# Second layer of a graph attention kernel: loops unrolled, row ends moved to GpSimd, part of the sign work moved to VectorE

### What is the reference?

```python
h = relu(layernorm(x))
Wh = h @ W
e = leaky_relu((Wh @ a1)[:, None] + (Wh @ a2)[None, :], slope)
e = where(adj > 0, e, -1e12)
x = x + elu(softmax(e, axis=1) @ Wh)
```

### What does the change do?

The instructions of the second layer's supers 1 to 7 are written out one after another instead of in a loop, on ScalarE, and, for the narrow form of the values, on TensorE and VectorE. GpSimd computes the row ends in twelve operations, each waiting for the one before it, apart from a reciprocal, which VectorE computes after the second group of the next super (GpSimd's reads and writes of `ends` begin when all eight banks are read). VectorE waits for the row ends of a super before it reads the banks of the next one. ScalarE takes the exponential after group 6 instead of group 5. In the supers 1 to 7 the last block of each of the groups 2 to 7 is compared by VectorE (1,024 elements, float32 in, 8 bit out), so ScalarE writes 58 sign blocks for a super instead of 64. VectorE splits both pieces of a group by two ANDs and then two XORs, rather than AND, XOR, AND, XOR. In the opening, the unpacking of the first group stands earlier, and the sum over the nodes for the mean row and its broadcast stand later on TensorE, in another bank.

```diff
+COMPARED = (2, 3, 4, 5, 6, 7)
...
+        minus_d = scale_c_lo
...
+        def opens(S):
+            return isinstance(S, int) and S == 0
+
+        def by_vector(S, g):
+            return not opens(S) and g in COMPARED
+
+        def signed_count(S, g, blocks):
+            if opens(S):
+                return GB * g + blocks
+            here = GB - 1 if by_vector(S, g) else GB
+            gone = sum(by_vector(S, h) for h in range(g))
+            return (GB * SWEEP - len(COMPARED)) * S + len(COMPARED) + GB * g - gone + min(blocks, here)
+
+        def compared_count(S, g):
+            return len(COMPARED) * S - len(COMPARED) + COMPARED.index(g) + 1
...
+            def finish_rows(S):
+                total8, x8, t8 = ends[:, :, 0, :], ends[:, :, 1, 0:F], ends[:, :, 0, 0:F]
+                den = ends[:, :, 0, F]
+                empty, full, inv = [ends_small[:, i, :] for i in range(3)]
+                steps = [ENDS_STEPS * S]
+
+                def then(ins):
+                    ins.then_inc(ends_step, 1)
+                    steps[0] += 1
+                    pool.wait_ge(ends_step, steps[0])
+
+                def spread(v, n):
+                    return v.unsqueeze(2).to_broadcast([P, ROWS, n])
+
+                pool.wait_ge(bank_read, ROWS * (S + 1))
+                for w, scale in ((0, scale_a), (1, scale_c)):
+                    then(nc.gpsimd.tensor_tensor(ends[:, :, w, :], ends[:, :, w, :],
+                                                 spread(scale[:, S * ROWS:(S + 1) * ROWS], C1), ALU.mult))
+                then(nc.gpsimd.tensor_tensor(total8, total8, ends[:, :, 1, :], ALU.add))
+                then(nc.gpsimd.tensor_scalar(empty, den, 0.0, None, ALU.is_equal))
+                then(nc.gpsimd.tensor_tensor(full, den, empty, ALU.add))
+                pool.wait_ge(inv_made, S + 1)
+                then(nc.gpsimd.tensor_tensor(x8, t8, spread(inv, F), ALU.mult))
+                then(nc.gpsimd.tensor_tensor(t8, mean_wh[:].unsqueeze(1).to_broadcast([P, ROWS, F]),
+                                             spread(empty, F), ALU.mult))
+                then(nc.gpsimd.tensor_tensor(x8, x8, t8, ALU.add))
+                nc.gpsimd.tensor_scalar(t8, x8, 0.0, None, ALU.min).then_inc(ends_neg, 1)
+                then(nc.gpsimd.tensor_scalar(x8, x8, 0.0, -1.0, ALU.max, ALU.add))
+                pool.wait_ge(rows_loaded, 16 * (S + 1))
+                then(nc.gpsimd.tensor_tensor(rows_io, x8, rows_io, ALU.add))
+                pool.wait_ge(ends_exp, S + 1)
+                nc.gpsimd.tensor_tensor(rows_io, t8, rows_io, ALU.add).then_inc(ends_ready, 1)
+
+            pool.wait_ge(mean_read, 1)
+            for S in range(SUPERS):
+                finish_rows(S)
...
                         slab = shallow_slab(S, g).bitcast(I8)
-                        for b in range(GB):
+                        for b in range(GB - 1 if by_vector(S, g) else GB):
...
-                    with act.Fori(1, SUPERS) as S:
+                    for S in range(1, SUPERS):
                         for g in range(SWEEP):
                             group_signs(S, g)
-                            if g == 5:
+                            if g == 6:
                                 ends_of(S - 1)
...
+                def sum_nodes(to):
+                    pe.wait_ge(inv_ready, 1 + 2 * l)
+                    for b in range(BLOCKS):
+                        mm = pe.matmul(to, inv_std[:, b:b + 1], xs[:, b, :], start=(b == 0),
+                                       stop=(b == BLOCKS - 1))
+                    mm.then_inc(mean_summed, 1)
+
+                if l == 0:
+                    sum_nodes(acc[1][0:1, 0:F])
...
+                                    elif r == ROWS - 2:
+                                        pe.wait_ge(mean_row_ready, 2)
+                                        pe.matmul(turn[1][:, 0:F], ones[0:1, :], mean_row[0:1, :], start=True,
+                                                  stop=True).then_inc(mean_done, 1)
...
                     def run(narrow):
-                        pe.wait_ge(mean_row_ready, 2)
-                        pe.matmul(turn[1][:, 0:F], ones[0:1, :], mean_row[0:1, :], start=True, stop=True
-                                  ).then_inc(mean_done, 1)
+                        sum_nodes(turn[1][0:1, 0:F])
                         for g in range(SWEEP):
                             group(0, g, narrow)
+                        if narrow:
+                            for S in range(1, SUPERS):
+                                for g in range(SWEEP):
+                                    group(S, g, True)
+                            return
                         with pe.Fori(1, SUPERS) as S:
                             for g in range(SWEEP):
-                                group(S, g, narrow)
+                                group(S, g, False)
...
+                    if l == 1 and g == 13:
+                        dve.wait_ge(turned, GROUPS + TILES // 8)
+                        unpack_group(0, 0)
...
+                    def split_pieces(S, g, p0, p1):
+                        size = GB // pieces_of(S, g)
+
+                        def halves(p):
+                            return [slab[:, p * size:(p + 1) * size, :].rearrange("p b c -> p (b c)").bitcast(U16)
+                                    for slab in (shallow_slab(S, g), steep_slabs[g % 2])]
+
+                        for p in range(p0, p1):
+                            shallow, steep = halves(p)
+                            if p == 0:
+                                dve.wait_ge(unpacked, SWEEP * S + g + 1)
+                            if p == pieces_of(S, g) - 1 and by_vector(S, g):
+                                dve.wait_ge(block_compared, compared_count(S, g))
+                            dve.wait_ge(block_signed, signed_count(S, g, (p + 1) * size))
+                            dve.nop(nofuse=True)
+                            nc.vector.tensor_tensor(shallow, shallow, steep, ALU.bitwise_and
+                                                    ).then_inc(shallow_made, 1)
+                        for p in range(p0, p1):
+                            shallow, steep = halves(p)
+                            dve.wait_ge(shallow_made, piece_count(S, g, p))
+                            dve.nop(nofuse=True)
+                            nc.vector.tensor_tensor(steep, steep, shallow, ALU.bitwise_xor).then_inc(steep_made, 1)
+
...
+                    def compare_last_block(S, g):
+                        dve.wait_ge(group_used, SWEEP * S + g - 3)
...
+                        nc.vector.tensor_scalar(shallow_slab(S, g).bitcast(U8)[:, GB - 1, :],
+                                                thresholds[:, bass.ds(S * ROWS * P, ROWS * P)],
+                                                minus_d[:, (g + 1) * GB - 1:(g + 1) * GB], 64.0,
+                                                ALU.is_lt, ALU.mult).then_inc(block_compared, 1)
 
                     def prepare(S, g):
+                        if by_vector(S, g):
+                            compare_last_block(S, g)
                         unpack_group(S, g)
-                        for p in range(pieces_of(S, g)):
-                            split_piece(S, g, p)
+                        if pieces_of(S, g) == 2:
+                            split_pieces(S, g, 0, 2)
+                        else:
+                            for p in range(pieces_of(S, g)):
+                                split_pieces(S, g, p, p + 1)
...
                     def read_banks(S, narrow):
+                        if not opens(S):
+                            dve.wait_ge(ends_ready, S)
                         read_low(S, 0, narrow)
                         for r in range(ROWS):
                             if r + 1 < ROWS:
                                 read_low(S, r + 1, narrow)
                             read_high(S, r, narrow)
-                        dve.wait_ge(bank_read, ROWS * S + ROWS)
...
-                    def finish_rows(S, stage):
...
                         dve.wait_ge(values_ready[1], VALUE_PARTS + 1)
                         dve.nop(nofuse=True)
                         nc.vector.tensor_copy(opening[:, WIDE_PARTS * C1:], shallow_values[:, 0].rearrange(
                             "p t c -> p (t c)")).then_inc(opening_ready, 1)
+                        split_pieces(0, 0, 0, 1)
                         dve.wait_ge(mean_summed, 2)
-                        nc.vector.tensor_scalar(mean_row[:], acc[1][0:1, 0:F], 1.0 / N, None, ALU.mult
+                        nc.vector.tensor_scalar(mean_row[:], turn[1][0:1, 0:F], 1.0 / N, None, ALU.mult
                                                 ).then_inc(mean_row_ready, 1)
-                        split_piece(0, 0, 0)
+                        split_pieces(0, 0, 1, 2)
                         dve.wait_ge(mean_done, 2)
                         nc.vector.tensor_copy(mean_wh[:], turn[1][:, 0:F]).then_inc(mean_read, 1)
```

(107 more changed lines are left out.)

### Where does the old version spend its time?

The page is one execution under the profiler, slowest core; times in us unless marked ns, Lnnn a source line. Parts: engine busy times, 40 slices in busy tenths (PEclk is TensorE's granted clock), DMA queues, the critical chain, the costliest instruction groups (busy, mean ns, idle before and its releaser), DMA issues.

```text
span 1396.7 us, 65459 instructions
## 1 busy us (share of the span) xinstructions
PE 1279.6 (92%) x25186; PEld 1257.9 (90%) x25186; DVE 1196.7 (86%) x3432; ACT 1192.2 (85%) x1316; POOL 413.2 (30%) x775
## 2 busy tenths in 40 slices
PE   8599999999999999999998778788889898989896
PEld 7599999999999999999998668788888898888896
DVE  3978888898889888988987788898988888888887
ACT  4688888888888888888884397999999999999993
POOL 2145555655665556555653000000000000000000
PEclk9699999999999999999999789999999999999998
DMA  8779999999999999999994210000000000000001
GB/s 187 188 130 195 201 191 205 204 200 196 208 200 202 197 202 201 202 201 200 202 193 110 62 71 2 10 6 15 2 18 2 19 2 19 2 19 2 19 2 25
DMA packets 115027, 157.56 MB, mean 113 GB/s; under 512 B 45952, under 2 KB 46336, under 8 KB 114880
## 3 DMA queue, kind: packets, MB, share of 16 engines
q0 software_dynamic: 74224, 136.09, 53.9%
q1 hardware_dynamic: 40080, 17.38, 5.0%
q10 hardware_dynamic: 576, 2.10, 0.4%
HBM read 285.48 MB, written 4.26 MB: 207 GB/s over the span
## 4 chain that ended last, share of the span: by engine, by line
PE 59%; ACT 15%; DVE 15%; issue 9%; DVEq 1%; DMA 0%; SPq 0%; POOL 0%; ACTq 0%; POOLq 0%
PE acc_steep L826 18%; PE acc_shallow L826 17%; PE pack L812 14%; ACT adj_in L484 8%; ACT work L484 7%; DVE adj_in L1115 4%; DVE adj_in L1102 2%; PE pack L761 2%; PE turn L761 2%; PE feat L761 2%; DVE work L1115 1%; PE feat L711 1%; DVE adj_in L1118 1%; PE acc_shallow L761 1%; PE acc_steep L761 1%
## 5 line engine op out<-in xcount | busy, mean ns | idle before, releaser
L530 ACT ACTIVATE sign<-thresholds,s_row 128x2048 bf16<-128x2048 f32 x256 | 512.3, 2001 | 39.4 <-PE pack L812 38.6
L364 POOL DMA_DIRECT2D adj_in<-in_adj x512 | 291.0, 571 | 153.6 <-PE pack L812 92.7
L826 PE MATMUL acc_steep<-steep_values,work 128*128 128x130 f16 x4096 | 285.0, 222 | 6.5 <-DVE work L1386 5.0
L826 PE MATMUL acc_shallow<-shallow_values,work 128*128 128x130 f16 x4096 | 281.2, 220 | 1.8 <-issue 1.7
L812 PE MATMUL pack<-powers,adj_in 128*128 128x8 bf16 x4096 | 265.5, 166 | 12.3 <-issue 9.4
L812 PE MATMUL pack<-powers,sign 128*128 128x8 bf16 x4096 | 264.5, 166 | 0.0
L484 ACT ACTIVATE adj_in<-thresholds,s_row 128x1024 int8 (+1 forms) x248 | 259.5, 1135 | 4.0 <-PE turn L761 4.0
L812 PEld LDWEIGHTS pack<-powers,adj_in 128*128 128x128 bf16 x4096 | 247.0, 96 | 11.0 <-issue 11.0
L484 ACT ACTIVATE work<-thresholds,s_row 128x1024 int8 (+1 forms) x240 | 251.0, 1135 | 3.9 <-issue 3.9
L826 PEld LDWEIGHTS acc_steep<-steep_values,work 128*128 128x128 fp8e4 x4096 | 244.1, 98 | 8.6 <-issue 5.7
L826 PEld LDWEIGHTS acc_shallow<-shallow_values,work 128*128 128x128 fp8e4 x4096 | 241.9, 97 | 2.0 <-issue 1.9
(11 more groups left out here) (258 smaller groups left out, 2030.0 us busy)
## 6 DMA issues: line engine op xcount, KB each, us to landing
adj_in<-in_adj POOLq DMA_DIRECT2D x512, 256.0 KB, 7.4
thresholds<-threshold SPq DMA_DIRECT2D x16, 512.0 KB, 7.6
packed_adj<-in_x_turned ACTq DMA_DIRECT2D x4, 512.0 KB, 6.1
x_in<-in_x SPq DMA_DIRECT2D x64, 32.0 KB, 5.2
x_after_layer<-x_out SPq DMA_DIRECT2D x64, 32.0 KB, 4.3
sign<-x_after_layer SPq DMA_DIRECT2D x8, 256.0 KB, 2.9
out_x<-sign SPq DMA_DIRECT2D x8, 256.0 KB, 3.2
adj_in<-x_after_layer POOLq DMA_DIRECT2D x2, 512.0 KB, 7.6
```

The source lines that it names most:

```text
L364: pool.dma_start(adj_in[:, slot, :], adj[rows_of_k, c * CHUNK:(c + 1) * CHUNK]).then_inc(adj_loaded[slot], 16)
L530: nc.scalar.activation(sign[:, slot:slot + 2, :].rearrange("p a b -> p (a b)"), thresholds[:, c * CHUNK:(c + 2) * CHUNK], ACT.Sign, bias=s ...
L826: mm = pe.matmul(acc[w][:, 0:values.shape[2] * C1], work[:, w, b, :], values[:, b, :, :].rearrange("p t c -> p (t c)"), start=(b == 0), st ...
```

### How long did it take before?

| | before |
|---|---|
| time, median of three runs | 1398.75 us (1397.59 to 1399.9) |
| the profiled execution | 1398.37 us, span 1396.7 us |
| busy share of the span: TensorE / VectorE / ScalarE / GpSimd | 92% / 86% / 85% / 30% |
| busy in 1115 to 1180 us (second layer): TensorE / VectorE / ScalarE / GpSimd | 58.48 / 56.31 / 61.78 / 0.00 us of 65 |
| granted TensorE clock, whole span / 1115 to 1180 us | 0.959 / 0.98 of full speed |

### Did it help?

New time over old: 0.997, so close to no change.

| | before | after |
|---|---|---|
| median of 20 runs, us | 1398.63 (1395.1 to 1403.99) | 1394.9 (1389.48 to 1399.2) |
| ratio to before, 95% interval | 1 | 0.997 (0.9957 to 0.9983) |
| the profiled execution / its span, us | 1398.37 / 1396.7 | 1396.15 / 1394.4 |
| granted TensorE clock, whole span | 0.959 | 0.958 |

The change makes the kernel 0.3% faster, some 4 us of the 40 that were forecast. The supers are shorter, but by half of what was forecast. From the first read of the banks (L1133 before, L1227 after) of one super to that of the next, supers 2 to 6 take 70.4 us before and 67.5 us after on average; the last one, from the end of the bank reads ahead of it to the end of its own, takes 65.0 and 65.9 us. The end of the program behind the last bank read grows from 10.8 to 17.4 us.

What follows compares the result with a forecast made beforehand. The prediction took ScalarE to bound the kernel before, and VectorE and TensorE in turn the new 64.5 us super. Supers -41 us, opening -3 and last row ends +4 sum to -40 us: 1359 us, between 1336 and 1384.

Steps and rivals of the forecast that it cites:

- VectorE gives up the row ends and is as busy as before: Second-layer super: VectorE loses row ends (estimated 6 us), takes six compares (at most 7.1 us), staying about equally busy.
- The strongest way to the other side: Supers: GpSimd and VectorE disturb each other, VectorE waits for late row ends; super 71 us, about 1407 us; slower 0.08.
- ScalarE sets the pace: Second layer before: 64 sign blocks, 66.9 us, plus 3.1 us waiting for row ends, make 70.0 of 70.4 us.
- shrinking gaps: VectorE in a super: its own gaps shrink when both pieces of a group are split together; no separate size given.
- TensorE has 63.3 us of its own, 3.7 us of them waits for the banks, which stay: Second-layer super: TensorE's own time is about 63.3 us, including 3.7 us of bank waits expected to remain.
- Six blocks fewer leave ScalarE 60.7 us: Second-layer super: ScalarE writes 58 sign blocks instead of 64, at 1.046 us each, leaving 60.7 us.
- 5.9 us less in each of the last seven supers: Second layer: a super falls from 70.4 to 64.5 us in each of the last seven, -41 us together.
- The opening and the tail: Opening, with unpacking and sum of nodes moved: about -3 us; last row ends, exposed on GpSimd: about +4 us.

### Why the prediction missed: the row ends slow VectorE from GpSimd, and VectorE was the pace

The forecast was 1359 us, with 64.5 us for a super of eight row tiles instead of 70.4; the kernel took 1394.9 us, 0.997 of before (0.9957 to 0.9983), and a super 67.5 us. The main cause of this small outcome is that moving the row ends to GpSimd, meant as relief for VectorE, takes away most of what the rest of the change gains. With the row ends put back on VectorE, and the rest of the change kept, the kernel took 1375.03 us, ratio 0.9826 (0.9799 to 0.9854); the move costs 19.9 us. Of these, 6.6 us are the longer end of the program behind the last bank read, where GpSimd is simply slower than VectorE; some 11 us are longer supers.

- **VectorE gives up the row ends and is as busy as before.** This step failed. VectorE gave up some 6 us and took six compares of 0.75 us (they were put at up to 1.18), but was then busy 65.73 us of a super of 67.69; with GpSimd's operations cut to 3 or 4 columns and all of VectorE's instructions kept, it was busy 58.17 us. The difference, 7.6 us a super, is what GpSimd costs VectorE at the least: more than the row ends that it took over. In that kernel a super took 60.9 us, the whole 1335.49 us (it leaves out most of the row ends, and its shorter tail is part of that).
- **How they slow each other** is seen in single instructions of the changed kernel. An unpacking instruction of 0.28 us that starts at 1243.60 us, while GpSimd multiplies from 1243.56 to 1244.63 us, lasts 1.17 us, until 1244.77; the next one, issued in the gap, takes 0.28 again. So eight instructions take 4.38 us instead of 1.7. The Trainium skill, page "SBUF — State Buffer", section "SBUF: two separate sides", says that the two engines share a pair of ports as an exclusive lock, held for a whole instruction by whichever starts first, a GpSimd operation or a VectorE instruction that works in a two-port mode or has two inputs in SBUF. The trace agrees for this pair: the 0.28 us instruction took 1.17 us and ended 0.14 us behind GpSimd's. It does not agree for GpSimd's minimum, which has one tensor as input: an unpacking instruction runs from 1257.86 to 1258.14 us, in its usual 0.28 us, while the minimum is recorded from 1257.05 to 1258.68 us; there the measurement decides, and VectorE is held for a part only.
- **The strongest way to the other side was this disturbance,** priced at 71 us a super and 1407 us. The disturbance came true, but not the wait that was named with it: in the supers VectorE never waited for GpSimd's row ends. The price lay between that and the forecast, 67.5 us a super. Its sign was already in the trace before: the first layer's GpSimd operation of 64 columns, 0.82 us on average, takes 0.37 us where VectorE is idle (at 767.65 us) and 0.85 us beside VectorE's instructions (at 120.85 us). It was kept out of the sum.
- **ScalarE sets the pace.** This step failed too. Before, ScalarE was busy 67.20 us of a super of 70.41, but waited for VectorE's row ends in the rest, and VectorE hardly waited for anyone: from 890 us on its waits for ScalarE add up to 5.8 us, 0.8 us a super (the main rows are below), and it waits for TensorE only at the last bank reads, 4.6 us. VectorE's own chain of dependent instructions set the 70.4 us. Taking the exponential one group later in the kernel before, which removes most of ScalarE's wait, changed nothing, ratio 1.0002 (0.9981 to 1.0024); ScalarE then only ran ahead, with 67 or 68 blocks a super in place of 64. Issuing two ANDs and then two XORs, which shortens VectorE's chain by 0.4 us a group, gave a super of 67.1 us and 0.9832 (0.9807 to 0.9858). This part of the change, which the forecast counted as shrinking gaps, carries the gain; of the instructions written out no gain beyond it is seen (with them, and neither GpSimd nor compares, 0.986, 0.9829 to 0.9892).

```profile
DVE adj_in L1102 <- issue: 22.5, 12, 2.1
...
DVE adj_in L1115 <- ACT adj_in L484: 2.2, 6, 1.2
DVE adj_in L1115 <- ACT work L484: 1.9, 10, 0.2
...
DVE work L1115 <- ACT work L484: 1.5, 8, 0.2
```

- **TensorE has 63.3 us of its own, 3.7 us of them waits for the banks, which stay.** This was misread. The 63.3 us match TensorE's busy time (63.09 us before) and hold no waits, and the waits did not stay: from 890 us on those for the bank reads fell from 25.9 to 1.4 us in the changed kernel. TensorE was no limit at 64.5 us either: with GpSimd's operations cut it was busy 60.53 us of a super, at a granted clock of 1.00 (0.98 before).
- **Six blocks fewer leave ScalarE 60.7 us.** The size was right, 60.88 us busy, but worth little here: VectorE bound the super, and without the compares the changed kernel took 1392.93 us, ratio 0.9935 (0.9912 to 0.9958). They count once VectorE is free: with GpSimd's operations cut, ScalarE was busy all of the 60.9 us.
- **5.9 us less in each of the last seven supers.** Six supers gained, 1.3 us in the first of them and 3.0 in the others on average; the last, which before already took 65.0 us, lost 0.9. In all 15 us, not 41.
- **The opening and the tail.** The opening was forecast 3 us shorter. From the first layer's first row end to the first bank read it took 814.4 us after and 812.2 before, so nothing was gained (812.9 to 817.6 in the other kernels with the new opening, 810.3 and 811.1 in the others with the old); the sum over the nodes now stands behind TensorE's branch and directly ahead of the first group (64 small products from 808.81 us, first group at 818.11 us), though VectorE has the group's first matrices ready at 812.65 us. The tail was forecast 4 us longer and is 6.6 us longer: GpSimd's twelve operations, with VectorE quiet, still take 12.8 us, VectorE's 6.7 before. The profiled execution of the changed kernel also came 4 us later to the first layer's first row end, a scatter that kernels with the same first layer show as well (81.4 to 86.4 us in the six others; 82.8 us before, 86.9 us here).

Left open: how the 19.9 us would fall if GpSimd's operations were placed where VectorE has instructions that do not collide; this was not tried.

### What carries over to other kernels?

Work moved from VectorE to GpSimd was not off VectorE's time here: operations that take GpSimd 12.8 us alone cost VectorE at least 7.6 us a super, and it had given away some 6 us. Before such a move, look in the trace before for a stretch where both engines work, and compare the same operation with and without the other engine beside it. To find the engine that sets the pace, ask which engine waits for no other, not which is busiest (here VectorE, 87% busy, and not ScalarE, 95% busy): dependent instructions leave small gaps, listed as "issue" or as waits for the engine itself, and these count as its work. When two chains of the same form are independent, put their first steps next to each other before anything larger is moved; here that alone was worth 3.3 us a super, 1.7% of the kernel.

### What did the runs show of the hardware?

- VectorE and GpSimd hold each other up, instruction by instruction: the 16-bit unpacking takes 0.28 us and at most 1.37 where GpSimd works, the ANDs and XORs 1.22 and at most 2.29, the compares 0.75 and at most 1.68. GpSimd is held as well: its maximum with 0 and addition of -1 on 512 elements took 1.95 us alone at the end and at most 2.66 beside VectorE. The views of the unpacking line and of this operation from 890 us on (minimum, median, maximum in ns):

```profile
L1028 DVE TENSOR_SCALAR adj_in<-packed_adj x448: 274/283/1367, 893.9 to 1363.2; 128x512 uint16<-128x512 uint16 x150
...
L454 POOL TENSOR_SCALAR sign<-sign x8: 1947/2133/2664, 919.7 to 1386.6; 128x512 f32<-128x512 f32 x8
```

- VectorE's loop return cost it two gaps inside the first unpacking of a super, which stretched it from 1.7 to 3.6 us and delayed its start by 1.9 us, and which the instructions written out do not have:

```profile
1238.27 0.29 DVE L1102 TENSOR_SCALAR adj_in<-packed_adj 128x512 uint16 x1 [1.91 <-issue]
1240.37 1.51 DVE L1102 TENSOR_SCALAR adj_in<-packed_adj 128x512 uint16 x7 [1.80 <-issue]
```

Once ScalarE sets the pace, as in the kernel before with only the order of ANDs and XORs changed, these 3.7 us of VectorE cost nothing that is seen in the time: a super takes 67.1 us there, and 67.1 us too with the instructions written out, the same order, and neither GpSimd nor compares.
